# A conditioned GRU with residual: the candidate in column halves, three projection groups ahead of it, GpSimd's subtraction moved

### Which function is being tuned?

```python
x: (32, 512, 512) float32, cond: (32, 512); U, W, C: (512, 512) each for z, r and the candidate
vz = cond @ C_z + b_z;  vr = cond @ C_r + b_r;  vh = cond @ C + b
xz = x @ W_z;  xr = x @ W_r;  xh = x @ W
def step(h, (xzt, xrt, xht)):              # 512 steps, one after the other
    z = sigmoid(xzt + h @ U_z + vz)
    r = sigmoid(xrt + h @ U_r + vr)
    hh = tanh(xht + (r * h) @ U + vh)
    return (1 - z) * h + z * hh
out = x + all states h
```

### Which lines change?

The candidate gets a PSUM tile of its own with a bank for each half of its columns, and one seed of its own behind `h_lo`. Its product is made of matmuls of 64 columns instead of 128; tanh, the product with z and the new state are done half by half. Three groups of projections instead of two stand ahead of it. R and Z are seeded together behind the reset. `turn_x` moves to the front of the step. GpSimd's subtraction moves from behind the result's addition of the step after to between `kept` and the result in the set's step 0, `high_x` is made one set further ahead, and the ScalarE steps of a set are 1, 2, 3 instead of 2, 3, 0.

```diff
--- before.py
+++ after.py
@@ -31,12 +31,12 @@
     HALVES = 2
     PARTS = ((0, 0), (0, 1), (1, 0))
     GROUPS = Q * len(PARTS)
-    BEFORE_C = 2
+    BEFORE_C = 3
     POW = 14
     LEAST = 2.0 ** -60
     SETS = T // SET
     TOTAL_STEP, POWER_STEP, UP_STEP, DOWN_STEP = 0, 1, 2, 2
-    SUM_STEP, WHOLE_STEP, HIGH_STEP, TURN_AHEAD = 2, 3, 0, 3
+    SUM_STEP, WHOLE_STEP, HIGH_STEP, LOW_STEP, TURN_AHEAD = 1, 2, 3, 0, 3
     UZ = G
     SPLITS = (UZ, R, Z, C)
     assert D == E and J * N == E and Q * B == N and T % STEPS == 0
@@ -80,7 +80,8 @@
         bias = sb("bias", [P, G, N])
         base = sb("base", [P, G, N])
         zeros = sb("zeros", [P, BANK], f16)
-        banks = [ctx.enter_context(nc.psum_tensor(f"banks{k}", [P, G, BANK], f32)) for k in range(2)]
+        banks = [ctx.enter_context(nc.psum_tensor(f"banks{k}", [P, 2, BANK], f32)) for k in range(2)]
+        c_bank = ctx.enter_context(nc.psum_tensor("c_bank", [P, HALVES, BANK], f32))
         p_bank = [ctx.enter_context(nc.psum_tensor(f"p_bank{k}", [P, BANK], f32)) for k in range(2)]
 
         def cell(k, g):
@@ -114,6 +115,12 @@
 
         def half(a):
             return slice(N // HALVES * a, N // HALVES * (a + 1))
+
+        def half_cols(j, a):
+            return slice(N * j + N // HALVES * a, N * j + N // HALVES * (a + 1))
+
+        def in_halves(tile):
+            return tile.rearrange("p (a n) -> p a n", a=HALVES)
 
         def part(j):
             return slice(B * j, B * (j + 1))
@@ -195,15 +202,16 @@
                 pool.wait_ge(z_keep, now)
                 nc.gpsimd.tensor_tensor(kept[:], keep[:], state[:, (tt - 1) % SLOTS], ALU.mult).then_inc(kept_ready, 1)
 
+                if tt % SET == LOW_STEP and not (last and m == STEPS // SET):
+                    sets = i * (STEPS // SET) + (m + 1)
+                    rest_of_x(m % 2, sets if first or last else pool.snap(sets))
+
                 o = j % OUTS
                 if t == 0 and (j >= OUTS or not first):
                     pool.wait_ge(result_out[o], 16 * J * (i * (BODY // OUTS) + j // OUTS))
                 pool.wait_ge(h_ready, HALVES * (s + 1) if first or last else pool.snap(HALVES * s + HALVES))
                 nc.gpsimd.tensor_tensor(result[o][:, t], x_nat[j % BUFS][:, t], state[:, tt % SLOTS], ALU.add)\
                     .then_inc(out_ready, 1)
-                if tt % SET == HIGH_STEP and not (last and m == STEPS // SET):
-                    sets = i * (STEPS // SET) + (m + 1)
-                    rest_of_x(m % 2, sets if first or last else pool.snap(sets))
 
             for tt in range(STEPS):
                 step(0, tt, True, False)
@@ -224,6 +232,19 @@
                                                 start=first and q == 0, stop=q == Q - 1, skip_group_check=True)
                 return last
 
+            def candidate_product(halves):
+                for h in range(HALVES):
+                    pe.wait_ge(*halves[h])
+                    qs = range(Q // HALVES * h, Q // HALVES * (h + 1))
+                    order = [(q, a) for a in range(HALVES) for q in qs] if h else [(q, a) for q in qs for a in range(HALVES)]
+                    for q, a in order:
+                        for j in range(J):
+                            last = nc.tensor.matmul(c_bank[part(j), a, 0:N // HALVES], reset_t[:, part(q)],
+                                                    u[:, C, q, half_cols(j, a)], start=False, stop=q == Q - 1,
+                                                    skip_group_check=True)
+                        if q == Q - 1:
+                            last.then_inc(c_mm, 1)
+
             def project(k, c, g0, g1):
                 for f in range(g0, g1):
                     q, (a, b) = f // len(PARTS), PARTS[f % len(PARTS)]
@@ -260,12 +281,12 @@
             pe.wait_ge(s_cond_t, 1)
             for g in range(G):
                 pe.wait_ge(s_c_in[g], 16 * J)
-                product(cell(1, g), cond_t, c_w[:, g], first=True).then_inc(s_base_mm, 1)
+                product(c_bank[:, 0, 0:N] if g == C else cell(1, g), cond_t, c_w[:, g], first=True).then_inc(s_base_mm, 1)
             pe.wait_ge(s_zeros, 1)
             pe.wait_ge(s_base, G)
-            for k in range(2):
-                for g in range(G):
-                    nc.tensor.matmul(banks[k][:, g], zeros[:, 0:P], zeros[:], start=True, stop=True).then_inc(s_bits, 1)
+            for tile in (*banks, c_bank):
+                for g in range(2):
+                    nc.tensor.matmul(tile[:, g], zeros[:, 0:P], zeros[:], start=True, stop=True).then_inc(s_bits, 1)
             pe.wait_ge(s_all_sum, 1)
             for m, g in enumerate(SPLITS):
                 pe.wait_ge(s_w_top, m + 1)
@@ -292,12 +313,13 @@
                 pe.wait_ge(seeded, now)
                 product(cell(k, R), h_t, u[:, R], halves=[(h_t_ready, a) for a in halves]).then_inc(r_mm, 1)
                 update_product(cell(k, Z), now).then_inc(z_mm, 1)
+                pe.wait_ge(c_seeded, now)
                 if fill:
                     if c == TOTAL_STEP and not (last and m >= SETS - 2):
                         total_x(TOTAL_STEP % 2, 0, 0, count(m + 3))
                     pe.wait_ge(x_t_ready, count(s + 3))
                     project(k, (c + 2) % SET, 0, BEFORE_C)
-                product(cell(k, C), reset_t, u[:, C], halves=[(reset_t_ready, a) for a in halves]).then_inc(c_mm, 1)
+                candidate_product([(reset_t_ready, a) for a in halves])
                 if fill:
                     project(k, (c + 2) % SET, BEFORE_C, GROUPS)
 
@@ -336,6 +358,7 @@
             act.wait_ge(x_scaled, 2)
             act.wait_ge(x_lo_ready, 1)
             whole_x(1)
+            high_x(1)
             for m, g in enumerate(SPLITS):
                 act.wait_ge(s_w_up, m + 1)
                 nc.scalar.activation(split_of(g, 0), stage_of(g), ACT.Copy, scale=w_up[:, g:g + 1]).then_inc(s_w_hi, 1)
@@ -353,8 +376,9 @@
                 act.wait_ge(z_mm, now)
                 nc.scalar.activation(keep[:], cell(k, Z), ACT.Sigmoid, scale=z_minus[:]).then_inc(z_keep, 1)
                 nc.scalar.activation(gate_z[:], cell(k, Z), ACT.Sigmoid, scale=z_down[:]).then_inc(z_gate, 1)
-                act.wait_ge(c_mm, now)
-                nc.scalar.activation(gate_c[:], cell(k, C), ACT.Tanh).then_inc(c_gate, 1)
+                for a in range(HALVES):
+                    act.wait_ge(c_mm, HALVES * s + (a + 1) if last else act.snap(HALVES * s + (a + 1)))
+                    nc.scalar.activation(gate_c[:, half(a)], c_bank[:, a, 0:N // HALVES], ACT.Tanh).then_inc(c_gate, 1)
 
                 def count(v):
                     return v if last else act.snap(v)
@@ -374,9 +398,9 @@
                     act.wait_ge(x_scaled, count(now_m + 3))
                     act.wait_ge(x_lo_ready, count(now_m + 2))
                     whole_x(m + 2)
-                if t == HIGH_STEP and more(1):
-                    act.wait_ge(x_t_ready, count(SET * now_m + TURN_AHEAD))
-                    high_x(m + 1)
+                if t == HIGH_STEP and more(2):
+                    act.wait_ge(x_t_ready, count(SET * (now_m + 1)))
+                    high_x(m + 2)
 
             with nc.Fori(0, PASSES - 1, engines=[act.engine], hint_back_edge=True) as i:
                 for tt in range(STEPS):
@@ -419,12 +443,15 @@
                 V.transpose(x_t[:, c].rearrange("p n a -> p (n a)").bitcast(i32),
                             x_parts[k][:, cols(c)].rearrange("p n a -> p (n a)").bitcast(i32)).then_inc(x_t_ready, 1)
 
-            def seed(k, d, gates):
-                for g in gates:
+            def seed(k, d):
+                for g in (R, Z):
                     last = V.scalar_tensor_tensor(cell(k, g), p_bank[k][:, cols(g)], x_down[d][:, g:g + 1], base[:, g],
                                                   ALU.mult, ALU.add)
-                    if g == C:
-                        last.then_inc(seeded, 1)
+                last.then_inc(seeded, 1)
+
+            def seed_c(k, d):
+                V.scalar_tensor_tensor(c_bank[:, :, 0:N // HALVES], in_halves(p_bank[k][:, cols(C)]), x_down[d][:, C:C + 1],
+                                       in_halves(base[:, C]), ALU.mult, ALU.add).then_inc(c_seeded, 1)
 
             def top_of_w(m):
                 g = SPLITS[m]
@@ -464,7 +491,7 @@
             dve.wait_ge(s_bias_in, 16 * J * G)
             for g in range(G):
                 dve.wait_ge(s_base_mm, g + 1)
-                V.tensor_tensor(base[:, g], cell(1, g), bias[:, g], ALU.add).then_inc(s_base, 1)
+                V.tensor_tensor(base[:, g], c_bank[:, 0, 0:N] if g == C else cell(1, g), bias[:, g], ALU.add).then_inc(s_base, 1)
             dve.wait_ge(s_base, G)
             top_of_w(0)
             scales_of_z()
@@ -474,10 +501,10 @@
             rest_of_w(G)
             link(V.tensor_scalar(w_down[:, Z:Z + 1], w_down[:, Z:Z + 1], z_up[:], None, ALU.mult))
             scale_down(0)
-            dve.wait_ge(s_bits, 2 * G)
```

(50 more changed lines are left out.)

### What did one profiled run look like?

One profiled execution on the slowest core, in us unless ns is written; L12 is line 12 of the kernel. 1 busy time (PEld: TensorE's weight loads), 2 busy tenths in 40 slices (PEclk: granted clock), 3 DMA queues, 4 the chain that ended last, 5 costly groups with the idle time before them and its releaser, 6 DMA issues.

```text
span 2452.5 us, 186249 instructions
## 1 busy us (share of the span) xinstructions
PE 2334.5 (95%) x83078; PEld 1921.6 (78%) x83078; DVE 1864.7 (76%) x7717; ACT 1045.2 (43%) x3091; POOL 629.8 (26%) x1165
## 2 busy tenths in 40 slices
PE   1999999999999999999999999999999999999998
PEld 1788887888788887888878888788887888878887
DVE  3777777777777777777777777777777777777776
ACT  1444444444444444444444444444444444444443
POOL 0222222222222222222222222222222222222222
PEclk8999999999999999999999999999999999999999
DMA  9101101101101101101111011011011011011000
GB/s 187 25 18 35 35 18 35 35 18 35 35 18 35 35 18 35 30 22 35 26 26 35 18 34 35 18 35 35 17 35 35 18 35 35 18 35 35 18 18 20
DMA packets 145362, 78.17 MB, mean 32 GB/s; under 512 B 9024, under 2 KB 140608, under 8 KB 145216
## 3 DMA queue, kind: packets, MB, share of 16 engines
q1 hardware_dynamic: 145216, 76.84, 13.1%
HBM read 43.25 MB, written 33.55 MB: 31 GB/s over the span
## 4 chain that ended last, share of the span: by engine, by line
PE 87%; DVE 9%; issue 1%; SPq 1%; ACT 1%; DMA 1%; ACTq 0%; POOLq 0%; POOL 0%; DVEq 0%
PE p_bank L231 40%; PE banks L223 34%; PE banks L253 12%; DVE h_lo L503 6%; DVE banks L424 2%; DMA w_stage<-in_L_cond_W_r_dram 1%; SPq L135 0%; ACT L352 0%; SPq L130 0%; PE p_bank L239 0%; DVE w_lo L446 0%; DVE w_top L432 0%; SPq L141 0%; ACT L350 0%; ACT gate_r L352 0%
## 5 line engine op out<-in xcount | busy, mean ns | idle before, releaser
L231 PE MATMUL p_bank<-w_hi,x_t 128*32 128x384 f16 x16384 | 1101.4, 327 | 5.7 <-DVE w_lo L446 5.7
L231 PE MATMUL p_bank<-w_lo,x_t 128*32 128x384 f16 x8192 | 704.0, 326 | 0.0
L231 PEld LDWEIGHTS p_bank<-w_hi,x_t 128*32 128x32 f16 x16384 | 467.4, 97 | 129.7 <-issue 6.0
L223 PE MATMUL banks<-u,reset_t 128*32 128x128 f32 x16384 | 551.0, 275 | 7.3 <-DVE reset_t L517 6.0
L223 PE MATMUL banks<-u,h_t 128*32 128x128 f32 x16384 | 540.0, 273 | 2.9 <-DVE h_t L533 2.9
L223 PEld LDWEIGHTS banks<-u,reset_t 128*32 128x32 f32 x16384 | 417.5, 109 | 151.9 <-DVE reset_t L517 129.4
L424 DVE SCALAR_TENSOR_TENSOR banks<-p_bank,x_down,base 128x128 f32<-128x128 f32 x1536 | 478.6, 342 | 47.3 <-PE p_bank L231 9.2
L223 PEld LDWEIGHTS banks<-u,h_t 128*32 128x32 f32 x16384 | 465.9, 110 | 45.8 <-DVE h_t L533 1.9
L202 POOL TENSOR_TENSOR result<-x_nat,state 128x128 f32<-128x128 f32 x512 | 234.2, 457 | 910.0 <-DVE state L531 910.0
L196 POOL TENSOR_TENSOR kept<-keep,state 128x128 f32<-128x128 f32 x512 | 234.5, 458 | 893.5 <-ACT keep L354 893.5
L515 DVE TENSOR_TENSOR reset<-gate_r,state 128x64 f32<-128x64 f32 x1024 | 208.6, 204 | 188.4 <-ACT gate_r L352 188.3
(11 more groups left out here) (55 smaller groups left out, 1884.9 us busy)
## 6 DMA issues: line engine op xcount, KB each, us to landing
x_nat<-in_x_dram SPq DMA_DIRECT2D x256, 128.0 KB, 3.1
out_dram<-result SPq DMA_DIRECT2D x256, 128.0 KB, 2.7
c_w<-in_L_cond_C_r_dram SPq DMA_DIRECT2D x4, 256.0 KB, 7.5
c_w<-in_L_cond_C_z_dram SPq DMA_DIRECT2D x4, 256.0 KB, 10.6
c_w<-in_L_cond_C_dram SPq DMA_DIRECT2D x4, 256.0 KB, 13.7
u<-in_L_cond_U_z_dram SPq DMA_DIRECT2D x4, 256.0 KB, 16.6
w_stage<-in_L_cond_W_r_dram SPq DMA_DIRECT2D x4, 256.0 KB, 17.9
w_stage<-in_L_cond_W_z_dram SPq DMA_DIRECT2D x4, 256.0 KB, 17.7
```

The lines of the kernel that those rows point to most:

```text
L223: last = nc.tensor.matmul(out[part(j)], turned[:, part(q)], weights[:, q, cols(j)], start=first and q == 0, stop=q == Q - 1, skip_group_ch ...
L231: last = nc.tensor.matmul(p_bank[k][part(j), 0:G * N], x_t[:, c, part(q), a], w[b][:, :, q, cols(j)], start=f == 0, stop=f == GROUPS - 1, ...
```

### How long did it take before?

| what | value |
|---|---|
| time, median of 3 | 2455.28 us (2454.91 to 2456.19) |
| time of the profiled execution, its span | 2454.7 us, 2452.5 us |
| granted TensorE clock, mean | 0.994 |
| TensorE matmuls busy | 2334.5 us (95%) |
| TensorE weight loads busy | 1921.6 us (78%) |
| VectorE busy | 1864.7 us (76%) |
| ScalarE busy | 1045.2 us (43%) |
| GpSimd busy | 629.8 us (26%) |

### Faster or slower?

Change in run time: -3.2%.

The changed kernel takes 2377.47 us (median of 4, 2376.82 to 2379.56), the one before beside it 2455.72 us. The ratio is 0.9683, 95% interval 0.9666 to 0.970: 78 us or 3.2% faster. The profiled execution's span is 2376.0 us.

The account below looks back on a forecast made before the run. TensorE, busy 95% of the span, was taken to bound the kernel. 2455 - 120 us of closed waits + 90 us of costs = 2425, leaned down to 2410 us, range 2345 to 2448.

Parts of the forecast that it names:

- both sources of the gain: TensorE's waits: 0.15 us a step for the turned reset before the candidate, 0.34 us one step in four for h_lo.
- Both gaps together are 0.94 us a set, 120 us, the most that can be had: Reset and h_lo waits on TensorE: 4 x 0.15 + 0.34 = 0.94 us per four steps, 120 us over 128 sets.
- TensorE waits some 0.4 us where `taken` is held, 50 us: Moved subtraction holds first half of taken some 0.8 us; shorter path leaves TensorE waiting some 0.4 us, 50 us in all.
- The candidate's seed pushes the reset in the step with `up_x` and `scale_down`, 0.2 us, 25 us: On VectorE the candidate's 0.36 us seed stands ahead of the reset; the product waits about 0.2 us, 25 us.
- 64 loads stream as 32 did, 0.03 us a step: Candidate product: twice the matmuls stream the same columns, weight loads not setting the pace; cost 0.03 us a step, 15 us.
- The rival of 1.6 us: Candidate's 64 loads keep the mean pace of 32: it takes 1.6 us, kernel about 2710 us; slower given 0.08.
- The halves make the path to `h_t` some 0.4 us shorter: From candidate product to h_t: halves save some 0.4 us, cutting TensorE's wait where taken is held some 0.8 us.
- The forecast's 90 us of costs: Costs set against the 120 us gain: held taken 50 us, candidate's seed 25 us, doubled weight loads 15 us.

### Why was the prediction right on the whole, and where it missed?

It said 2410 us within 2345 to 2448; measured were 2377.5 us. The direction and both sources of the gain were right, the cost side was too large, and it gave the halves a part that they do not have.

**Main cause.** Two waits of TensorE were closed by two small edits that need each other. In the kernel before, TensorE waited for the turned reset ahead of three candidates in four (1.02 us for 0.87), and once in a set of four steps for `h_lo`, which took 1.27 us for 0.29 because GpSimd's subtraction, 1.29 us, ran beside it (with the subtraction moved away it took 0.29). With the third projection group alone the kernel took 2428.6 us (-26), with the moved subtraction alone 2426.0 us (-28), with the two and no halves 2372.5 us: -82 us, more than the 54 us of the sum. Alone, each edit loses a part of its gain around the step with the hold. With the third group alone, that step was a ring of candidate, tanh, `taken`, state, `h_t`, `h_hi`, `h_lo` and the projections ahead of the next candidate: the third group put its 0.16 us into the ring and took nothing out, the step took 5.06 us (4.99 before, 4.38 in the other steps), and the wait for `h_lo` that the profile shows grew from 0.34 to 0.50 us. With the subtraction moved alone, the fourth candidate began to wait for the turned reset like the other three, 0.15 us. Together, the group covers that wait in all four steps.

**"Both gaps together are 0.94 us a set, 120 us, the most that can be had": right in the sum, not in its parts.** TensorE's own work in a set before, from its chain, is 4 x (0.87 + 0.67 + 0.33 + 0.87 + 1.62) + 0.05 = 17.49 us, and a set took 18.41: 0.92 us of waits. But the reset was waited for in three steps only, 0.40 us in all (candidates of 1.03, 1.02 and 0.96 us); the fourth candidate follows the late `h_lo` and takes 0.87. The `h_lo` wait is more than the 0.34 us that the view of waits shows, which counts only from the modelled end of the matmul before. From TensorE's timeline before:

```profile
1208.98 0.41 PE L253 MATMUL banks<-uz_hi,h_hi 128*32 128x128 f16 x16
...
1209.96 0.41 PE L253 MATMUL banks<-uz_hi,h_lo 128*32 128x128 f16 x16 [0.35 <-DVE h_lo L503]
```

By starts, the third part of the Z product came 0.98 us behind the first, where two parts take 0.44 us (1204.47 to 1204.91 in a step without the hold): 0.54 us.

**"TensorE waits some 0.4 us where `taken` is held, 50 us": the term that was mis-sized.** It waits 0.18 us. The hold, how much longer the first half of `taken` lasts because the subtraction runs beside it, was forecast at some 0.8 us and measured 0.43 (0.65 for 0.22). Reckoned from the end of the candidate's product, the subtraction was forecast to end 0.90 us later (1203.05 - 1202.15) and ended 0.75 us later (1205.71 - 1204.96), and `taken` was forecast to be ready 0.05 us ahead of that end (1202.1) and was ready 0.17 us behind it (1205.13). A further part of the hold fell into slack. In an ordinary step of the changed kernel the first half of `h_t` ended at 1197.08 and the R product's first matmul started at 1197.41, 0.33 us later; in the step with the hold these are 1206.34 and 1206.39, 0.05 us apart, so 0.28 of the 0.43 us cost nothing. With the subtraction in quarters, no hold was left and the kernel took 18 us less: this is what the term was worth.

**"The candidate's seed pushes the reset in the step with `up_x` and `scale_down`, 0.2 us, 25 us": wrong.** In that step after the change, `scale_down` ends at 1194.40, gate r at 1194.43, and the reset starts at 1194.46. The seed of R has left this place and `h_lo` starts earlier, so the seed of C fits in.

**"64 loads stream as 32 did, 0.03 us a step": right.** 0.89 us for 0.87. The rival of 1.6 us fell.

**"The halves make the path to `h_t` some 0.4 us shorter", and so carry the hold: right in sign, of no worth here.** From the candidate's first matmul to the end of the first half of `h_t` an ordinary step took 2.29 us before and 2.02 us after, 0.27 us less. Yet the kernel without any halves took 2372.5 us, and 2377.5 us with them. The shorter path did shorten the wait at the hold: a set less TensorE's own work is 17.76 - 4 x 4.37 - 0.05 = 0.23 us without halves and 17.73 - 4 x 4.38 - 0.05 = 0.16 us with them; but the doubled matmuls take about half of that back. In all, the halves with the seeds and `turn_x` in their new places win 0.03 us a set (17.73 for 17.76), 4 us over the kernel; behind the last `x_sum` row the span is 4.9 us longer, and the loop is some 4 us later at its start (the first `x_sum` row beyond 140 us at 148.72 for 144.76).

In sum: 0.92 us of waits a set removed, 0.16 left at the R product (17.73 less the work of 4 x 4.38 + 0.05), 0.02 us more on each of the four candidates. That is 0.68 us, over 122 sets 82.4 us, less 6 us at the ends: the 76.5 us between the spans. The forecast's 90 us of costs were about 35: 0.24 us in 122 sets and the 6 us at the ends.

### What carries over to other kernels?

Before a costly restructuring (halves, more instructions), run the small edits that come with it alone and together: here the two small ones did all of it. The gains of two such edits need not add up: while one long wait holds a step, filler work moved to a place ahead of the held product gives nothing in that step. And where GpSimd must read SBUF for over a microsecond, cut it into pieces that end before VectorE's next operation with two SBUF inputs, or it moves its hold from one place to another. The best kernel here, 2359.1 us, has the quarters and the halves; the quarters without the halves were not run.

### What did the runs show of the hardware that was not expected?

- The idle time that the profile puts down to a wait on TensorE can be smaller than what is lost: 0.35 us shown for the late `h_lo`, 0.54 us by the starts. The parts of the Z product start 0.22 us apart, while the profile models each as 0.41 us long, so a wait of up to 0.2 us is hidden behind the modelled end of the part before.
- At the end of the program, where TensorE's last two sets stand as straight code and not in a loop, TensorE in the kernel with the doubled matmuls stands idle seven times without a releaser that the profile shows (0.16 to 1.32 us, 4.7 us in all). In each kernel without them this happens once, for 0.35 to 0.78 us. From TensorE's timeline after:

```profile
2337.39 0.36 PE L242 MATMUL c_bank<-u,reset_t 128*32 128x64 f32 x10 [0.77 <-issue]
...
2348.82 0.36 PE L242 MATMUL c_bank<-u,reset_t 128*32 128x64 f32 x11 [1.32 <-issue]
```

From the last `x_sum` row to the end all four kernels with matmuls of 64 columns take 62.1 to 63.7 us, the four without 58.8 to 59.1 us. The queue of instructions q14 moved 145 packets for 130. That the supply of instructions is behind it was not tested.
